# Two norms of layer 1 normalized tile by tile on ScalarE, with only the shift on VectorE

## What was changed

The two norms' rows are made by ScalarE, one activation (Identity with a scale and a bias per partition) for each tile, as the layer norm's already were; VectorE makes only the bias, minus the mean times the inverse root, for eight tiles in one instruction. The bias gets a buffer for each norm. The semaphore that tells that the rows are there (`n10_xn`, `n11_xn`) is now raised by ScalarE.

```diff
-        d1, d2, shifted = sb("d1", [P, BT]), sb("d2", [P, BT]), sb("shifted", [P, BT])
+        d1, d2 = sb("d1", [P, BT]), sb("d2", [P, BT])
+        shifted = {n: sb("shifted_" + n, [P, BT]) for n in ("n10", "ln", "n11")}
...
         @block.scalar
...
+            def normalize(n, norm, ready, done):
+                act.wait_ge(ready, n + 1)
+                for t in range(BT):
+                    act.activation(m.rows[:, n * BT + t, :], m.X[:, n * BT + t, :], ACT.Identity,
+                                   bias=shifted[norm][:, t:t + 1], scale=rstd[norm][:, t:t + 1]).then_inc(done, 1)
...
                             root(rstd["n10"][:], rstd["n10"][:], n10_var, b + 3, logs, n10_rstd)
                         if valid(b - 1):
                             apply(b - 1)
+                        if valid(b + 2):
+                            normalize(b + 2, "n10", n10_shift, n10_xn)
...
                     if s == 7 and valid(b - 1):
                         root(rstd["n11"][:], rstd["n11"][:], n11_var, b, logs, n11_rstd)
+                        normalize(b - 1, "n11", n11_shift, n11_xn)
...
         @block.vector
...
-            def normalize(n, norm, ready, done):
-                dve.wait_ge(ready, n + 1)
-                for t in range(BT):
-                    dve.tensor_scalar(m.rows[:, n * BT + t, :], m.X[:, n * BT + t, :], mean[norm][:, t:t + 1],
-                                      rstd[norm][:, t:t + 1], ALU.subtract, ALU.mult).then_inc(done, 1)
...
-            def shift_norm(n):
-                dve.wait_ge(ln_rstd, n + 1)
-                dve.scalar_tensor_tensor(shifted[:], mean["ln"][:], -1.0, rstd["ln"][:], ALU.mult, ALU.mult).then_inc(ln_shift, 1)
+            def shift_norm(n, norm, ready, done):
+                dve.wait_ge(ready, n + 1)
+                dve.scalar_tensor_tensor(shifted[norm][:], mean[norm][:], -1.0, rstd[norm][:], ALU.mult, ALU.mult
+                                         ).then_inc(done, 1)
...
-                            normalize(b + 2, "n10", n10_rstd, n10_xn)
+                            shift_norm(b + 2, "n10", n10_rstd, n10_shift)
...
-                        normalize(b - 1, "n11", n11_rstd, n11_xn)
+                        shift_norm(b - 1, "n11", n11_rstd, n11_shift)
```

More of the change, by code:

```diff
@@ L70, in setup @@
         gate_raw = sb("gate_raw", [P, 2, 2, NBATCH, P])
-        small, big, s_silu, s_modT, s_modB, s_v, s_exp = (
-            sem(n) for n in ("small", "big", "s_silu", "s_modT", "s_modB", "s_v", "s_exp"))
-        s_abs = sem("s_abs")
+        small, big, s_act, s_modT, s_modB, s_v = (
+            sem(n) for n in ("small", "big", "s_act", "s_modT", "s_modB", "s_v"))
         s_bank_read = sem("s_bank_read")
@@ L79, in setup @@
         lnb = sb("lnb", [P, P])
-        s_early, s_counted = sem("s_early"), sem("s_counted")
+        s_early = sem("s_early")
         norm = make_norm(nc, ctx, m, 0, 0, [ps[:, 3, :], ps[:, 5, :]])
@@ L137, in _ @@
             act.wait_ge(s_early, 16 * n_early[0])
-            act.activation(scT[:], cT[:], ACT.Silu).then_inc(s_silu, 1)
+            act.activation(scT[:], cT[:], ACT.Silu).then_inc(s_act, 1)
             for b in range(NBATCH):
@@ L141, in _ @@
             act.wait_ge(small, 16 * n_small[0])
-            act.activation(m.negA0[:], alog0[:], ACT.Exp).then_inc(s_exp, 1)
-            act.activation(m.negA1[:], alog1[:], ACT.Exp).then_inc(s_exp, 1)
+            act.activation(m.negA0[:], alog0[:], ACT.Exp).then_inc(s_act, 1)
+            act.activation(m.negA1[:], alog1[:], ACT.Exp).then_inc(s_act, 1)
             act.wait_ge(s_modB, 16)
@@ L148, in _ @@
                     src = ps[:, GATE_BANK[l][g], 0:NBATCH * P].rearrange("p (b d) -> p b d", b=NBATCH)
-                    act.activation(gate_raw[:, l, g], src, ACT.Abs).then_inc(s_abs, 1)
+                    act.activation(gate_raw[:, l, g], src, ACT.Abs).then_inc(s_act, 1)
             act.wait_ge(s_bank_read, 1)
@@ L155, in _ @@
         def _(pe):
-            pe.wait_ge(s_silu, 1)
+            pe.wait_ge(s_act, 1)
             for l in range(2):
@@ L192, in _ @@
             for t in range(TILES):
-                dve.bn_stats(m.stats[:, t, :], m.X[:, t, :]).then_inc(s_counted, 1)
-            dve.wait_ge(s_counted, TILES)
+                step(dve.bn_stats(m.stats[:, t, :], m.X[:, t, :]))
+            dve.wait_ge(s_v, steps[0])
             for b in range(NBATCH):
@@ L218, in _ @@
             step(dve.tensor_tensor(m.gb1[:, 0, :], m.gb1[:, 0, :], m.gb1[:, 1, :], ALU.add))
-            dve.wait_ge(s_exp, 2)
+            dve.wait_ge(s_act, 3)
             step(dve.tensor_scalar(m.negA0[:], m.negA0[:], -1.0, None, ALU.mult))
@@ L222, in _ @@
             dve.wait_ge(s_modB, 16)
-            dve.wait_ge(s_abs, 4)
+            dve.wait_ge(s_act, 7)
             for l in range(2):
@@ L1207, in combine @@
         fetched, before = m.rows_fetched, m.fetches
-        gated, x_done, stored = sem("gated"), sem("x_done"), sem("stored")
+        x_done, stored = sem("x_done"), sem("stored")
         block = ctx.enter_context(nc.Block())
@@ L1214, in _ @@
                 if g >= BUFFERS:
-                    pool.wait_ge(x_done, g - BUFFERS + 1)
+                    pool.wait_ge(x_done, 2 * (g - BUFFERS + 1))
                 for t in range(g * GROUP, (g + 1) * GROUP):
@@ L1226, in _ @@
                 dve.tensor_tensor(ys[:], ys[:], m.gate[:, 1, 1, g // 2, :].unsqueeze(1).broadcast_to([P, GROUP, P]),
-                                  ALU.mult).then_inc(gated, 1)
-                dve.wait_ge(gated, g + 1)
+                                  ALU.mult).then_inc(x_done, 1)
+                dve.wait_ge(x_done, 2 * g + 1)
                 dve.tensor_tensor(m.X[:, tiles, :], m.X[:, tiles, :], ys[:], ALU.add).then_inc(x_done, 1)
@@ L1233, in _ @@
             for g in range(GROUPS):
-                sp.wait_ge(x_done, g + 1)
+                sp.wait_ge(x_done, 2 * g + 2)
                 sp.dma_start(m.out[g // 2, g % 2 * COL:(g % 2 + 1) * COL, :].rearrange("(t p) d -> p t d", p=P),
@@ L1315, in middle @@
         total = sb("total", [P, TILES])
-        names = ("piece_done piece_read silu_done conv_step combined small hats_done n10_var n10_rstd n10_xn "
-                 "ln_var ln_rstd ln_shift ln_applied n11_var n11_rstd n11_xn modulated10 modulated11 added "
+        names = ("piece_done piece_read silu_done conv_step combined small hats_done n10_var n10_rstd n10_shift n10_xn "
+                 "ln_var ln_rstd ln_shift ln_applied n11_var n11_rstd n11_shift n11_xn modulated10 modulated11 added "
                  "dt_done dtv_done dt_step soft_done dA_done sums_done cum_done exps_done dtl_done "
@@ L1321, in middle @@
                  "x_done below_done ex_done").split()
-        (piece_done, piece_read, silu_done, conv_step, combined, small, hats_done, n10_var, n10_rstd, n10_xn,
-         ln_var, ln_rstd, ln_shift, ln_applied, n11_var, n11_rstd, n11_xn, modulated10, modulated11, added,
+        (piece_done, piece_read, silu_done, conv_step, combined, small, hats_done, n10_var, n10_rstd, n10_shift, n10_xn,
+         ln_var, ln_rstd, ln_shift, ln_applied, n11_var, n11_rstd, n11_shift, n11_xn, modulated10, modulated11, added,
          dt_done, dtv_done, dt_step, soft_done, dA_done, sums_done, cum_done, exps_done, dtl_done,
@@ L1662, in apply @@
                 for t in range(BT):
-                    ins = act.activation(o[:, t, :], o[:, t, :], ACT.Identity, bias=shifted[:, t:t + 1],
+                    ins = act.activation(o[:, t, :], o[:, t, :], ACT.Identity, bias=shifted["ln"][:, t:t + 1],
                                          scale=rstd["ln"][:, t:t + 1])
                 ins.then_inc(ln_applied, 1)
+            def normalize(n, norm, ready, done):
[3 more added lines that the diff above has]
+                                   bias=shifted[norm][:, t:t + 1], scale=rstd[norm][:, t:t + 1]).then_inc(done, 1)
             act.preload_act_table_set("natural_log_exp_and_others")
@@ L1928, in _ @@
                         if valid(b - 1):
-                            shift_norm(b - 1)
+                            shift_norm(b - 1, "ln", ln_rstd, ln_shift)
                         if valid(b + 2):
```

## What the kernel has to compute

```python
h = _layernorm(x, axis=-1) * (1 + ca) + sa
x = x + ga * _L1_attn_ref(h, ...)     # projections, conv, silu, ssd, rms norm, layer norm
h = _layernorm(x, axis=-1) * (1 + cb) + sb
x = x + gb * _L1_ffn_ref(h, ...)      # router, experts
# _layernorm(x) = (x - mean) / sqrt(var + eps)
```

## Where the time went without the edit

| | |
|---|---|
| median of 3 runs | 1268.5 us (1268.35 to 1269.3) |
| profiled execution, its own time | 1269.43 us |
| its span in the profile | 1267.6 us |
| mean granted TensorE clock | 0.824 |
| busy in the span: TensorE | 902.7 us (71%) |
| VectorE | 930.2 us (73%) |
| ScalarE | 576.2 us (45%) |
| GpSimd | 769.0 us (61%) |
| 906 to 984 us of `middle`, 78 us: TensorE / VectorE / ScalarE / GpSimd | 60.10 / 64.00 / 45.76 / 32.27 us |
| 984 to 1058 us of `middle`, 74 us: the same | 66.60 / 59.50 / 50.35 / 38.72 us |

### Profiler output for the unedited kernel

One profiled execution on the slowest core, in us unless ns is written; L12 is line 12 of the kernel. 1 busy time (PEld: TensorE's weight loads), 2 busy tenths in 40 slices (PEclk: granted clock), 3 DMA queues, 4 the chain that ended last, 5 costly groups with the idle time before them and its releaser, 6 DMA issues. The chain is left out here.

```text
span 1267.6 us, 14522 instructions
## 1 busy us (share of the span) xinstructions
PE 902.7 (71%) x4200; PEld 578.5 (46%) x4200; DVE 930.2 (73%) x1848; ACT 576.2 (45%) x1202; POOL 769.0 (61%) x493
## 2 busy tenths in 40 slices
PE   4758786978697868676189953788886978519940
PEld 3413322432343233234189951346554667519940
DVE  6429699979997999895967764778696879464522
ACT  1344563456445644551044421356747496207620
POOL 0049698868986898881077737756534437217636
PEclk9778897988898889787589985878877968559975
DMA  6035254425442444323023322211101111052223
GB/s 174 1 105 195 86 171 142 155 69 170 143 172 70 166 147 168 133 83 133 0 72 90 100 56 52 55 50 43 47 9 43 42 42 43 17 174 70 65 62 96
DMA packets 67230, 117.69 MB, mean 93 GB/s; under 512 B 10640, under 2 KB 40528, under 8 KB 67024
## 3 DMA queue, kind: packets, MB, share of 16 engines
q1 hardware_dynamic: 60496, 103.12, 25.0%
q0 software_dynamic: 6656, 13.64, 4.7%
HBM read 102.52 MB, written 14.22 MB: 92 GB/s over the span
## 5 line engine op out<-in xcount | busy, mean ns | idle before, releaser
L682 POOL TENSOR_TENSOR ma_bu<-ma_u,ma_row_b 128x1024 f32<-128x1024 f32 x128 | 305.4, 2397 | 74.6 <-DVE decay_ps L761 47.9
L469 PE MATMUL y_ps<-ma_h,ident 128*128 128x512 f32 x512 | 271.7, 672 | 67.2 <-POOL ma_h L689 46.8
L761 DVE TENSOR_TENSOR_SCAN decay_ps<-decay_ps,ma_bu 128x512 f32<-128x512 f32 x192 | 240.3, 1251 | 45.9 <-ACT decay_ps L587 35.4
L587 ACT ACTIVATE decay_ps<-ma_delta,negA 128x512 f32<-128x512 f32 x256 | 172.5, 687 | 203.3 <-DVE ma_h L771 202.7
L469 PEld LDWEIGHTS y_ps<-ma_h,ident 128*128 128x128 f32 x512 | 105.5, 214 | 219.8 <-issue 118.5
L1079 POOL DMA_INDIRECT s_rows<-xs,take x112 | 124.7, 1113 | 119.3 <-POOLq L844 82.9
L771 DVE TENSOR_TENSOR ma_h<-decay_ps,ma_row_c 128x512 f32<-128x512 f32 x192 | 128.8, 671 | 0.0
L1096 PE MATMUL s_up_ps<-s_xt,s_w 128*128 128x128 f32 x896 | 122.6, 282 | 0.0
L1096 PEld LDWEIGHTS s_up_ps<-s_xt,s_w 128*128 128x128 f32 x896 | 113.2, 198 | 0.0
L1385 POOL DMA_INDIRECT mi_y<-ys,where x64 | 66.3, 1036 | 36.0 <-POOLq L1055 18.4
L1105 PE MATMUL s_out_ps<-s_w,s_ht 128*128 128x128 f32 x608 | 86.3, 276 | 0.7 <-DVE s_outs L1172 0.7
(11 more groups left out here) (290 smaller groups left out, 1770.4 us busy)
## 6 DMA issues: line engine op xcount, KB each, us to landing
ma_row_b<-bc_rows SPq DMA_DIRECT2D x64, 512.0 KB, 4.0
ma_row_c<-bc_rows SPq DMA_DIRECT2D x64, 512.0 KB, 4.8
mi_cs<-cs_rows SPq DMA_DIRECT2D x32, 256.0 KB, 3.3
ys<-s_outs SPq DMA_DIRECT2D x28, 256.0 KB
w<-in_experts SPq DMA_DIRECT2D x1, 4112.0 KB, 13.1
w<-in_experts SPq DMA_DIRECT2D x1, 3072.0 KB, 10.6
xs<-rows SPq DMA_DIRECT2D x4, 512.0 KB, 3.5
out<-X SPq DMA_DIRECT2D x8, 256.0 KB, 2.3
```

The source lines that it names most:

```text
L469: mm = pe.matmul(y_ps[j][:, col(c)], m.ident[:], h[g % HS][:, col(c)], start=False, stop=True, skip_group_check=True)
L587: act.activation(decay[s % DS][:], delta[b % 2][j][:, col(c)], ACT.Exp, scale=m.negA0[:, j, n:n + 1]).then_inc(decay_done, 1)
L682: pool.tensor_tensor(bu[g % BUS][:], u[b % 2][j][:], row_b[q % BS][:], ALU.mult).then_inc(bu_done, 1)
L761: dve.tensor_tensor_scan(dst, d[:], bu[g % BUS][:, col(c)], past if c else 0.0, ALU.mult, ALU.add).then_inc(scan_done, 1)
```

## On the chip

Change in run time: +1.1%.

The changed kernel takes 1282.3 us (median of 6 runs, 1280.91 to 1283.54), the kernel before 1268.6 us (6 runs, 1267.84 to 1269.3): 1.0108 of the time before, 95% interval 1.0095 to 1.0121, so 13.7 us more, clear of the noise. In a later comparison the same two took 1283.4 and 1268.7 us, ratio 1.0111 (1.0091 to 1.0131).

The account below looks back on a forecast made before the run. The prediction held that no one engine limits the middle pipeline throughout. It summed 4.5 (first norm) - 3 (second norm) + 2.8 (serial start and end) to about 4 us, took 3, and forecast 1271.5 us, range 1263 to 1277 us.

Parts of the forecast that it names:

- Slower was the likelier way of its chances: Whole kernel: the prediction gave slower 0.50, within 0.2% 0.28, faster 0.22.
- No single engine is the limit, and in that round ScalarE works without a gap while VectorE waits: Second full round of the middle pipeline: ScalarE almost gapless from 943 to 972 us; VectorE waits 4.04, then 5.78 us.
- 21 us leave VectorE and 25 us come to ScalarE: All 64 normalizations: ScalarE gains 25 us, at 3.17 us for eight; some 21 us leave VectorE, which keeps eight small shifts.
- The first norm costs 1.5 us in each of three rounds, 4.5 us, since part is absorbed: Just ahead of the silu in ScalarE's full stretch: 3.17 us push the silu back, counted as 1.5 us in three rounds.
- The second norm gives back 3 us over two rounds: After VectorE's wait for ScalarE's root: a cheaper norm, with what follows starting earlier, gives back 3 us over two rounds.
- The exchange of 4.89 us for about 3.6 us: Second norm, after VectorE's wait: VectorE's 4.89 us are replaced by about 3.6 us on ScalarE, shift included.
- The serial start and end cost 1.4 us each: Serial chain: ScalarE makes eight tiles before reading the first turned half; 2.38 us becomes 3.8 us, at end and start.
- The other side, 1262 us, if VectorE were the limit in more places: Later rounds: VectorE limits more often and a third of the 21 us is used, giving 1262 us; faster had 0.22.

## Looking back

### Why the prediction was wrong

The prediction said 1271.5 us, with a range of 1263 to 1277 us; the changed kernel takes 1282.3 us. Slower was the likelier way of its chances, and that the first norm's activations push back what stands behind them in ScalarE's queue was right. But 3 us were forecast and 13.7 us measured: this push was priced far too low in one round, and the second norm, which was to give time back, cost some.

The main cause: ScalarE's queue is full in the fifth of the pipeline's nine rounds (round 1, in which batch 1 is scanned), from the first norm's root to the second's, and the eight activations of 3.08 us were put into it ahead of the read of the turned rows into `hT`, which TensorE must have before it goes on. That stretch took 28.55 us before and takes 33.18 us after. Work of no use of 3.1 us, added to the kernel before on ScalarE in the same place four times, with the norms left on VectorE, made the stretch 33.13 us and the kernel 1.0051 of its time (6.5 us). The same work in the second norm's place, where ScalarE had been waiting, cost 1.0020 (2.5 us). In the second profile of the changed kernel (a run of 1283.4 us) the last logits of the stage come 14.9 us later than before: 3.3 us of it are there by the end of the third round, 4.2 us are lost in the fourth and 7.3 us in one step of the fifth, and what follows nets to almost nothing.

Point by point:

- **No single engine is the limit, and in that round ScalarE works without a gap while VectorE waits.** Held. VectorE's saving brought nothing: in the fifth round it waited 8.18 us for TensorE's outputs where it had waited 0.59 us.
- **21 us leave VectorE and 25 us come to ScalarE.** Held: 21.1 and 24.3 us of busy time. One activation takes 479 ns, eight in a row 3.17 us. By the Trainium skill, "ScalarE: Activation LUTs", section "What ACT_TABLE_LOAD costs", an activation with scale and bias as pointer operands takes 186 ns and about 93 ns for each of the two and 0.833 ns for each column, and neighbours overlap by about 93 ns; that makes an estimated 479 ns and starts 386 ns apart for 128 columns, and the trace agrees: eight in a row would be 3.18 us.
- **The first norm costs 1.5 us in each of three rounds, 4.5 us, since part is absorbed.** The failed step. In the fifth round nothing was absorbed and more was added: 3.08 us of activations, and 1.57 us in which ScalarE waited longer for TensorE, whose granted clock was 0.53 there where it had been 0.79; the four matmuls that it waited for took 3.78 us where they had taken 2.22 us. Counted by the start of each tile's product with the gate, tile 13 came 5.27 us later against tile 11 than before: 7.24 us were lost from tile 12 to 13, after 1.97 us that VectorE's saving had given back one step earlier. Those 1.97 us had themselves been lost just ahead, between tiles 9 and 11, where among other things an operation of 8 columns took 1.25 us on VectorE instead of 0.17 us. The other two rounds fit the forecast or stay under it: in the third 1.2 us from the root to the second read of `hT` (3.66 to 4.89 us), in the fourth 0.8 us from the root to the first read (5.22 to 6.05 us). In the fourth ScalarE had waited 2.48 us for VectorE just ahead of that read, and this wait took up most of the 3.1 us; the fifth round had no such wait there.
- **The second norm gives back 3 us over two rounds.** Failed as well. The gain was there for one step: 3.44 us up to tile 15. It was taken back in the next, 3.28 us, since ScalarE reads `hT` only behind its eight tiles and its next decays, and TensorE's outputs stand behind that read: from the root to the read it took 6.57 us before and takes 7.96 us. The exchange of 4.89 us for about 3.6 us was also too low: from the end of the root to the last row it is 5.34 us (4.92 us before), because VectorE's shift of 8 columns took 2.08 us there. It began beside an operation of GpSimd and ended with it. With this norm alone on ScalarE the kernel took 1.0035 of the time before, 4.4 us more, not less.
- **The serial start and end cost 1.4 us each.** Near enough for the stretch that it named: 1.15 us at the start (root to second read, 3.69 to 4.84 us) and 1.25 us at the end. But at the start TensorE's granted clock was 0.56 over the 7.4 us behind this stretch, where it had been 0.68 over 6.3 us, and from the second read of `hT` to the fourth read behind it took 1.13 us more (6.28 to 7.41 us). Near the end ScalarE's square of the last tile, tile 31, stood behind the eight tiles:

```profile
1091.11 3.19 ACT L1670 ACTIVATE rows<-X,mi_shifted_n,mi_rstd_n 128x128 f32<-128x128 f32 x8 [0.23 <-DVE mi_shifted_n L1857]
1094.20 0.40 ACT L1657 ACTIVATE mi_yq<-mi_yv 128x256 f32<-128x256 f32 x1
```

  This is the changed kernel. The square's input (VectorE's product with the gate) was begun at 1091.74 us, 2.46 us ahead. With the second norm on VectorE and the first on ScalarE, the distance is 0.46 us (1096.84 to 1097.30 us):

```profile
1097.30 0.42 ACT L1657 ACTIVATE mi_yq<-mi_yv 128x256 f32<-128x256 f32 x1 [3.29 <-DVE mi_yv L1843]
```

- **The other side, 1262 us, if VectorE were the limit in more places.** It was not: in no kernel that was run did giving VectorE less to do win time that lasted over more than a few tiles.

By halves the measured sum is: first norm alone on ScalarE 8.5 us (ratio 1.0067, 1.0043 to 1.0091), second norm alone 4.4 us (1.0035, 1.0021 to 1.0048), together 12.9 of 13.7 us, so the second norm has a price of its own, though part of it may be the slower course below. Of the first norm's share, ScalarE's time alone explains the larger part (6.5 us with the added work). The rest wasn't isolated; at the start of the stage the change lost 3.4 us where the added work lost 1.6 us, and there the rows themselves come later, by a handover to VectorE and back and by 390 ns a tile. That a later arrival of the rows is not what costs in the fifth round is shown: with the first norm's rows made ahead of the layer norm on ScalarE, so that TensorE gets them 3 us earlier, the same steps lost 5.65 us. That kernel took 1.0147 of the time before; where its further 4 to 5 us come from stays open.

Up to 3.2 us of the 13.7 may not come from ScalarE's queue at all. In the fourth round the two profiles of the changed kernel differ by that much, and the kernel with only the second norm moved is 3.3 us behind the kernel before there, with the same work: the issue of one gather on GpSimd took 2.04 us instead of 0.94 us, and VectorE ran later behind it. All three profiles with both norms' rows made by VectorE (the kernel before and the two with added work) had the short one, and four of the five with a norm moved had the long one. Whether the change brings it about, or how often either kernel falls into it, no run shows. The quickest run of the changed kernel, 1279.13 us, is the one profiled with the short one.

The fall of TensorE's clock was read from the rows and not tested by a run of its own: 1.56 us on four matmuls in the fifth round and 1.14 us on eight at the start of the stage (5.32 to 6.46 us); behind the second norm in the fifth round the changed kernel won 0.91 us on eight (6.28 to 5.37 us). The Trainium skill, "TensorE: Matmul & The Clock Gate", Part 1 on the clock gate, says that an idle array is at 1.2 GHz and that activity releases it to 2.4 GHz, in a rhythm of its own, so that the moment varies between runs of one kernel. The windows agree with the first part: 0.53 right behind a stretch in which TensorE was busy for half of the time.

### What to carry to other kernels

Before work is moved to an engine with a low share of busy time, read that engine's timeline at the very place: a queue that is full up to an instruction that others wait for passes on every microsecond that is put ahead of it, however idle the engine is on average. Then ask what stands behind the moved work in the same queue (here the read of the turned rows and the square of the last tile), and who waits for that. Add to the price what TensorE loses when its clock is lower behind its waits. And before a difference is put down to a change, profile the same kernel twice.

### What the runs showed of the hardware

- The price of added work was here half as much again as the work. In the fifth round 3.1 us of added activations, useful or not, became 4.6 us of ScalarE's stretch, with the same 1.50 and 1.11 us of waiting for TensorE in both kernels, where it had been 0.78 and 0.26 us. The difference is TensorE's clock: four matmuls of 512 columns took 3.78 us in both, and 2.22 us before.
- One kernel can take either of two courses. In round 0 the issue of one gather on GpSimd took 0.94 us in one profile of the changed kernel and 2.04 us in the other, and the two are 3.2 us apart three tiles later. With the same work as in the kernel before, two convolution steps of VectorE took 3.66 us instead of 2.62 us, and an operation of 8 columns behind them 1.22 us instead of 0.17 us; it was begun at 870.91 us beside a product of GpSimd that ran from 870.84 to 872.10 us, and ended at 872.13 us. A difference of 3 us between single profiles of this kernel is therefore no evidence.
- A tiny operation of VectorE can last as long as the GpSimd operation that it meets. The shift of 8 columns took 0.16 or 0.17 us in six places, 0.74 us in a seventh, and 2.08 us in the fifth round, where it ended at 983.21 us with a GpSimd operation that ran from 980.85 to 983.20 us. The Trainium skill, "SBUF — State Buffer", section "Who interferes with whom", says that a VectorE instruction with two inputs in SBUF contends with a GpSimd instruction that reads SBUF, and that the shared ports are locked for a whole instruction. The lengths and ends of both operations of 8 columns agree with such a lock, which no run here took away.
